# A decoder layer in one launch: the high parts of queries and keys stored once in DRAM, and the clearing of a scratch tensor moved to another stage and queue

## The diff under test

The DRAM images of the stacks hold two slots (high, low) instead of three. Each half of the rows of a stack is read by two loads instead of one: the queries take slots 0 and 1 from (high, low) and slot 2 from high; the keys take slots 1 and 2 from (high, low) and slot 0 from high. A step has four stack writes instead of six and eight stack loads instead of four; the bytes read stay the same. The zeros of the expert rows are written from SyncE's queue at the end of each step of cross-attention, and no longer from ScalarE's queue in self-attention. SyncE waits for them at the end of cross-attention.

```diff
+PARTS = 2
 (self_attention, SyncE)
-            def parts_out(b, kind, parts, order, done):
-                for slot, part in enumerate(order):
-                    image = stacks_dram[b.par, kind][:, HD * slot:HD * slot + HD, :].rearrange("c d (s t) -> (d s) c t", t=N)
+            def parts_out(b, kind, parts, done):
+                for part in range(PARTS):
+                    image = stacks_dram[b.par, kind][:, HD * part:HD * part + HD, :].rearrange("c d (s t) -> (d s) c t", t=N)
                     sp.dma_start(image, parts[:, part].bitcast(F32)).then_inc(done[b.par], 16)
...
-                    sp.wait_ge(q_out[l.par], 16 * SLOTS * (l.n // 2 + 1))
-                    sp.wait_ge(k_out[l.par], 16 * SLOTS * (l.n // 2 + 1))
-                    for kind, stack in ((0, q_stack), (1, k_stack)):
+                    sp.wait_ge(q_out[l.par], 16 * PARTS * (l.n // 2 + 1))
+                    sp.wait_ge(k_out[l.par], 16 * PARTS * (l.n // 2 + 1))
+                    for kind, stack, both, again in ((0, q_stack, 0, PARTS), (1, k_stack, 1, 0)):
                         for c in range(2):
-                            sp.dma_start(stack[l.n % STACKS][SIDE * c:SIDE * c + ROWS].rearrange("r s t -> r (s t)").bitcast(F32),
-                                         stacks_dram[l.par, kind, c]).then_inc(stack_in[l.n % STACKS], 16)
+                            for slot, parts in ((both, PARTS), (again, 1)):
+                                row = SIDE * c + HD * slot
+                                sp.dma_start(stack[l.n % STACKS][row:row + HD * parts].rearrange("r s t -> r (s t)").bitcast(F32),
+                                             stacks_dram[l.par, kind, c, 0:HD * parts]).then_inc(stack_in[l.n % STACKS], 16)
...
-                    parts_out(p, 0, q_hl, (0, 1, 0), q_out)
+                    parts_out(p, 0, q_hl, q_out)
                     sp.wait_ge(read[BANK["KT"]], use(i, "KT"))
-                    parts_out(p, 1, k_hl, (0, 0, 1), k_out)
+                    parts_out(p, 1, k_hl, k_out)
...
 (self_attention, ScalarE)
-                if s.inside():
-                    if s.n == 0:
-                        act.wait_ge(rows_zero, 1)
-                    act.dma_start(expert_rows.rearrange("(k p) d -> p k d", p=P)[:, s.n * CLEAR:(s.n + 1) * CLEAR, :],
-                                  no_rows[:].unsqueeze(1).broadcast_to([P, CLEAR, D])).then_inc(rows_cleared, 16)
...
 (cross_attention, SyncE, at the end of a step)
                 if (i + 2).inside():
                     load_context(i + 2)
+                if i.inside():
+                    if i.static and i.n == 0:
+                        sp.wait_ge(rows_zero, 1)
+                    sp.dma_start(expert_rows.rearrange("(k p) d -> p k d", p=P)[:, bass.ds(i.n * CLEAR, CLEAR), :],
+                                 no_rows[:].unsqueeze(1).broadcast_to([P, CLEAR, D])).then_inc(rows_cleared, 16)
...
 (layer)
-    stacks = dram("stacks", (2, 2, KC, SLOTS * HD, HALF * N))
+    stacks = dram("stacks", (2, 2, KC, PARTS * HD, HALF * N))
```

More of the change, by code:

```diff
@@ L170, in heads_of, with self_attention @@
         return heads_dram.rearrange("(h d) (r w) -> h r d w", h=H, w=HD)
-def self_attention(nc, a, heads_dram, stacks_dram, ident, expert_rows, w_sgu, w_sdn, w_cross, low, bridge):
+def self_attention(nc, a, heads_dram, stacks_dram, ident, w_sgu, w_sdn, w_cross, low, bridge):
     pipe = Pipeline(-2, 2, 2, NB + 1, [("MT1", 1, -1), ("QK0", 0, 2), ("QK1", 1, 2), ("V", 0, 2), ("MT0", 1, 0),
@@ L219, in self_attention @@
         w_raw = in_space(4096, KC * 3 * D).rearrange("p (c n) -> p c n", c=KC)
-        no_rows = sb("no_rows", [D])
         s_raw = [sb(f"s_raw{p}", [512]) for p in range(2)]
@@ L233, in self_attention @@
         tables_in = sem("tables_in")
-        rows_zero = sem("rows_zero")
-        rows_cleared = sem("rows_cleared")
         weights_hi = sem("weights_hi")
@@ L394, in step @@
                     if p.n >= 2:
-                        sp.wait_ge(stack_in[(p - 2).n % STACKS], 64 * ((p - 2).n // STACKS + 1))
-                    parts_out(p, 0, q_hl, (0, 1, 0), q_out)
+                        sp.wait_ge(stack_in[(p - 2).n % STACKS], 128 * ((p - 2).n // STACKS + 1))
+                    parts_out(p, 0, q_hl, q_out)
                     sp.wait_ge(read[BANK["KT"]], use(i, "KT"))
-                    parts_out(p, 1, k_hl, (0, 0, 1), k_out)
+                    parts_out(p, 1, k_hl, k_out)
                 j = i.n - S_FIRST
@@ L405, in _ @@
             pipe.steps(sp, step)
-            sp.wait_ge(rows_cleared, 16 * NB)
         @block.tensor
@@ L430, in scores @@
                     if n == 0:
-                        pe.wait_ge(stack_in[s.n % STACKS], 64 * (s.n // STACKS + 1))
+                        pe.wait_ge(stack_in[s.n % STACKS], 128 * (s.n // STACKS + 1))
                     if H * s.n + n >= SCORES:
@@ L637, in step @@
                         if p.n >= 1:
-                            act.wait_ge(q_out[(p - 1).par], 16 * SLOTS * ((p - 1).n // 2 + 1))
+                            act.wait_ge(q_out[(p - 1).par], 16 * PARTS * ((p - 1).n // 2 + 1))
                         hi_of(i, "QT", q_hl, q_hi)
                         if p.n >= 1:
-                            act.wait_ge(k_out[(p - 1).par], 16 * SLOTS * ((p - 1).n // 2 + 1))
+                            act.wait_ge(k_out[(p - 1).par], 16 * PARTS * ((p - 1).n // 2 + 1))
                         hi_of(i, "KT", k_hl, k_hi)
@@ L775, in _ @@
         def _(pool):
-            pool.memset(no_rows[:], 0.0).then_inc(rows_zero, 1)
             for p in range(STACKS):
@@ L847, in __init__, with cross_attention @@
         self.hid_lo = ctx.enter_context(nc.semaphore("hid_lo"))
-def cross_attention(nc, a, heads_dram, x2_all, x2T_hl, logits, ident, w_cross, places, shared, bridge):
+def cross_attention(nc, a, heads_dram, expert_rows, x2_all, x2T_hl, logits, ident, w_cross, places, shared, bridge):
     pipe = Pipeline(-1, 2, 14, NB + 1, [("XQ", 2, -1), ("PJ", 3, 0), ("AT", 1, 1), ("S2", 5, -1), ("X2T", 4, -2), ("XV", 7, -1),
@@ L937, in cross_attention @@
         routed = sem("c_routed")
+        rows_zero = sem("rows_zero")
+        rows_cleared = sem("rows_cleared")
+        no_rows = sb("no_rows", [D])
         heads_in_dram = bridge.heads_of(heads_dram)
@@ L990, in step @@
                     load_context(i + 2)
+                if i.inside():
[3 more added lines that the diff above has]
+                                 no_rows[:].unsqueeze(1).broadcast_to([P, CLEAR, D])).then_inc(rows_cleared, 16)
             pipe.steps(sp, step)
+            sp.wait_ge(rows_cleared, 16 * NB)
             sp.wait_ge(x2_out, 16 * NB)
@@ L1432, in step @@
                     context_lo(s)
+            pool.memset(no_rows[:], 0.0).then_inc(rows_zero, 1)
             pipe.steps(pool, step)
@@ L2184, in layer @@
         bridge = Bridge(nc, ctx, w_dn.rearrange("p e r n -> p (e r n)"), w_cross)
-        self_attention(nc, a, heads, stacks, ident, xs, w_sgu, w_sdn, w_cross, low, bridge)
+        self_attention(nc, a, heads, stacks, ident, w_sgu, w_sdn, w_cross, low, bridge)
         logits = sb("logits", [TILES, NR])
@@ L2189, in layer @@
         shared = Hidden(nc, ctx, places.hid, w_sgu)
-        cross_attention(nc, a, heads, x2_all, x2T_hl, logits, ident, w_cross, places, shared, bridge)
+        cross_attention(nc, a, heads, xs, x2_all, x2T_hl, logits, ident, w_cross, places, shared, bridge)
         back_end(nc, a, logits, x2_all, x2T_hl, w_sgu, w_sdn, w_cross, w_dn, places, shared, xs, ys, out, ident)
```

## The program it belongs to

```python
def reference(x, ctx_1024, ...):
    x = _layernorm(x + _L0_attn_ref(x, qkv_w, qkv_b, proj_w, proj_b))
    x = _layernorm(x + _L0_xattn_ref(x, ctx_1024, Wq, bq, Wk, bk, Wv, bv))
    x = _layernorm(x + _L0_ffn_ref(x, gate_w, w_gate_up, w_down, ...))
    return x

# self-attention, for each of 16 sequences
q = q * cos + _rotate_half(q) * sin
k = k * cos + _rotate_half(k) * sin
attn = softmax(einsum('abhqd,abhkd->abhqk', q, k) * hd ** -0.5)
out = einsum('abhqk,bhkd->abhqd', attn, v)
```

## Where the time went without the edit

| what | value |
|---|---|
| median of three runs | 959.24 us (952.53 to 969.18) |
| the profiled execution's own time | 961.0 us |
| span of the profile | 959.2 us, 19423 instructions |
| TensorE busy | 823.9 us, 86% |
| VectorE busy | 630.3 us, 66% |
| ScalarE busy | 465.3 us, 49% |
| GpSimd busy | 404.7 us, 42% |
| DMA | 162.65 MB, mean 170 GB/s |
| self-attention in steady state | roughly 96 to 336 us |
| cross-attention in steady state | roughly 430 to 576 us |

### One profiled run, no edit

The page is one execution under the profiler, slowest core; times in us unless marked ns, Lnnn a source line. Parts: engine busy times, 40 slices in busy tenths (PEclk is TensorE's granted clock), DMA queues, the critical chain, the costliest instruction groups (busy, mean ns, idle before and its releaser), DMA issues. The chain is left out here.

```text
span 959.2 us, 19423 instructions
## 1 busy us (share of the span) xinstructions
PE 823.9 (86%) x6018; PEld 673.9 (70%) x6019; DVE 630.3 (66%) x1473; ACT 465.3 (49%) x1104; POOL 404.7 (42%) x424
## 2 busy tenths in 40 slices
PE   3489788988898978699999998799979999999993
PEld 2366555655566644488898886588769999988883
DVE  5357686776786754167776776666637777838886
ACT  1125466665565657255666554235425455523443
POOL 3442243343343300467777761077740000057773
PEclk9677899899898979799999999799989999999997
DMA  2758998999999892556666631257644555534642
GB/s 77 188 147 216 254 230 217 230 235 267 260 230 218 206 260 78 94 107 140 146 144 139 148 122 66 94 198 254 225 142 146 158 171 169 163 94 133 198 131 89
DMA packets 194516, 162.65 MB, mean 170 GB/s; under 512 B 82576, under 2 KB 179472, under 8 KB 191376
## 3 DMA queue, kind: packets, MB, share of 16 engines
q1 hardware_dynamic: 177808, 134.50, 54.6%
q0 software_dynamic: 6144, 16.79, 5.4%
q10 hardware_dynamic: 10496, 10.49, 3.2%
HBM read 81.91 MB, written 75.37 MB: 164 GB/s over the span
## 5 line engine op out<-in xcount | busy, mean ns | idle before, releaser
L754 DVE TENSOR_REDUCE neg_m<-ps_s 128x2 f32<-128x512 f32 x256 | 164.2, 686 | 66.2 <-PE ps_s L444 66.1
L618 ACT ACTIVATE probs<-ps_t 128x512 f32<-128x512 f32 x256 | 139.9, 600 | 67.9 <-PE ps_t L450 65.1
L444 PE MATMUL ps_s<-k_stack,q_stack 48*128 48x256 f32 x512 | 111.3, 336 | 48.9 <-DMA q_stack<-m_rows 24.2
L444 PEld LDWEIGHTS ps_s<-k_stack,q_stack 48*128 48x128 f32 x512 | 78.2, 208 | 101.4 <-issue 72.5
L111 PE MATMUL ps_f<-w_cross,w_sgu 128*128 128x512 f32 x552 | 133.6, 392 | 0.6 <-issue 0.6
L2142 POOL DMA_INDIRECT w_gu<-expert_outputs,pos x64 | 65.0, 1015 | 155.3 <-DMA expert_outputs<-low 136.8
L111 PEld LDWEIGHTS ps_f<-w_cross,w_sgu 128*128 128x128 f32 x552 | 100.9, 189 | 19.8 <-issue 0.7
L450 PE MATMUL ps_t<-q_stack,k_stack 49*128 49x256 f32 x512 | 112.2, 339 | 2.3 <-ACT probs L618 2.3
L111 PE MATMUL ps_g<-w_qkv,x_hl 128*128 128x512 f32 (+1 forms) x384 | 98.6, 411 | 16.8 <-DVE w_qkv L680 11.8
L793 POOL TENSOR_TENSOR w_dn<-w_dn 128x512 f32<-128x512 f32 x32 | 40.7, 1272 | 139.8 <-DVE w_dn L702 139.8
L111 PEld LDWEIGHTS ps_g<-w_qkv,x_hl 128*128 128x128 f32 x384 | 71.5, 230 | 30.5 <-DVE w_qkv L680 11.5
(11 more groups left out here) (209 smaller groups left out, 1648.5 us busy)
## 6 DMA issues: line engine op xcount, KB each, us to landing
stacks<-q_hl SPq DMA_DIRECT2D x48, 256.0 KB, 4.6
stacks<-k_hl SPq DMA_DIRECT2D x48, 256.0 KB, 4.6
q_stack<-stacks SPq DMA_DIRECT2D x32, 384.0 KB, 5.9
k_stack<-stacks SPq DMA_DIRECT2D x32, 384.0 KB, 9.3
expert_rows<-no_rows ACTq DMA_DIRECT2D x16, 640.0 KB, 4.7
low<-expert_rows SPq DMA_DIRECT2D x79, 128.0 KB, 2.1
expert_outputs<-low SPq DMA_DIRECT2D x79, 128.0 KB, 1.8
x2T_parts<-x_hl SPq DMA_DIRECT2D x32, 256.0 KB, 2.3
```

The source lines that it names most:

```text
L444: by_query = pe.matmul(ps_s[(H * s.n + n) % SCORES][:, k * N:(k + 1) * N], q[q_rows, slab, k * P:(k + 1) * P], kk[q_rows, slab, :], start= ...
L618: act.activation(probs[:, n % RING], ps_t[n % 2].rearrange("p (t q) -> p t q", t=TT), ACT.Exp).then_inc(exp_done, 1)
L754: dve.tensor_reduce(neg_m[c][:, :, row], ps_s[(H * s.n + n) % SCORES].rearrange("p (t k) -> p t k", t=TT), AX.X, ALU.max, negate=True).the ...
```

## Forecast, written ahead of the run

Self-attention was taken as near its DMA limit, with only what TensorE waits for on the path; cross-attention's DMA engines had room. Sum: 959 - 15 - 6 + 2 = 940 us, 8 times in 10 between 918 and 960 us.

## On the chip

Change in run time: -3.3%.

The kernel after takes 930.76 us (median of 4 runs, 924.04 to 934.44) against 962.34 us for the kernel before in the same comparison: a ratio of 0.9667, 95% interval 0.9617 to 0.9716. It is 31.6 us faster. The spans of the two profiles, 930.3 and 959.2 us, differ by 28.9 us.

What follows compares the result with a forecast made beforehand.

Steps and rivals of the forecast that it cites:

- the 92 to 97% share of the DMA engines: Self-attention, windows from 144 to 288 us: DMA engines busy 92 to 97%, so a stage of about 300 us near its limit.
- 31 us of DMA time for the clears and 25 for the third writes: Self-attention: 16 clears (10.5 MB) and 32 stack writes (8.4 MB) leave, some 55 us of full DMA time.
- TensorE's stops: 15 us forecast: Self-attention, ahead of the score matmuls: 15 of the 20.5 us of stops ending with the maxima's load come back.
- The clock: 6 us forecast: Self-attention: TensorE, with fewer stops, is granted a clock above 0.9, about 6 us more gained.
- Cross-attention: 2 us forecast: Cross-attention: the clear adds about 2 us of DMA time to a 12 us step; 2 us lost on the whole stage.
- The strongest case for a slower kernel: Clear on SyncE's queue delays 16 cross-attention steps by 2 us, late maxima return only 10: 980 us; slower by over 2%: 0.09.
- The extra issues: Self-attention: four more load issues in each step, same bytes read; no term in the sum, late maxima in the slower case.

## Afterwards

### Why the prediction was right in direction and range, and short in size

**The main cause.** The change took 18.9 MB of writes out of self-attention, most of all from the start of its steps. There the parts of queries and keys are written to DRAM, and they must have landed before the next sequence's stacks can be loaded on the same queue. The time from the first of these writes to the first of these loads fell from 9.50 to 5.65 us, and a step, one sequence of the pipeline, from 20.42 to 17.92 us. With the clear moved to cross-attention alone the kernel was 20.3 us faster (ratio 0.9775, 0.9707 to 0.9843), with the stacks changed alone 13.1 us (0.989, 0.9811 to 0.997); the whole change gave 31.6 us (0.9667, 0.9617 to 0.9716). With the whole change, but the third part still written to a slot that no load waits for, the kernel took 940.52 us, as with the clear moved alone (942.68 us): so the gain of the stacks came from making fewer writes, and not from a shorter wait of the loads for them.

**The place counted beside the bytes.** The prediction took the 92 to 97% share of the DMA engines as the sign of a stage near its limit, in which any DMA time that leaves helps. This step was half wrong. With the clear merely shifted from the start to the middle of the same step, the kernel was 15.3 us faster (0.9832, 0.9766 to 0.9899), and a second clear added in the middle cost 9.0 us by the medians (1.0073, 1.0027 to 1.0119). So by the medians the larger part of the 20.3 us that the clear cost came from where it stood; the share is known only roughly, as the intervals reach from some 10 to 23 us for the shift and from 15 to 28 us for the move. At the start of the step the clear ran beside the stack writes. These took 4.6 us to land before, 3.9 us with the clear in the middle, 3.5 us with the clear moved out alone and 2.8 us after the whole change. The Trainium skill's page "DMA: Bandwidth & Descriptors", section "Queues, rings and completion order", says that a DMA engine takes turns between the queue rows that have work for it, a packet at a time. The trace agrees that far that a clear on ScalarE's queue slowed writes on SyncE's, 4.6 us with it and 3.5 without; that the turns go by packets no run here shows.

**DMA time was not time of the kernel.** The prediction counted 31 us of DMA time for the clears and 25 for the third writes, some 55 in all, and rightly did not book it as gain: the kernel gained 31.6 us.

**TensorE's stops: 15 us forecast, 19.3 us measured.** The prediction took only the 20.5 us of stops that a row put down to the load of the score maxima, and expected 15 of them back. For the same matmuls TensorE's idle time fell from 32.8 to 13.5 us, so the term was too small in sum, and it was composed wrongly: the stops named after the maxima gave back 8.0 us (20.5 to 12.5), about half of what was forecast, and the 11.2 us named after ScalarE's exponentials, which it put at nothing, gave back 10.9. That the sum came near is in part luck. The exponentials did not become faster. ScalarE had been waiting, 19.2 us in all, for pieces of the weights of later parts of the layer, whose loads SyncE issues right behind the stack writes, and after the change it waited 0.8 us. So the row named the right engine, and the cause lay one wait further back, on the queue that the change relieved. The name of the maxima is less certain: the view of the stack loads lists the same eight stops as waits of TensorE's weight loads for them (24.2 us).

**The clock: 6 us forecast, 8.7 us measured.** TensorE, which stopped less, was granted 0.97 instead of 0.91 over the stretch, and the same work took 198.5 instead of 207.2 us of busy time. After a stop of 2.4 us the kernel before worked at a clock of 0.85, 0.50 and 0.80 in the next three windows of 2 us. The direction and the kind of this term were right; that the stops alone moved the clock was not tested by itself.

**Cross-attention: 2 us forecast, none measured.** The stage took 213.1 us before and 212.8 us with 640 KB more in each step, its DMA share rising from 0.52 to 0.67. The strongest case for a slower kernel was that the clear delays the next loads of heads by 2 us in each step. These loads did land later, 4.7 us after their issue in the median (402 to 532 us) instead of 3.8 us (430 to 560 us before), but the stops of TensorE's matmuls in the same two stretches stayed at 4.5 us.

**The extra issues** were put at nothing in the sum, and nothing was seen: with the clear moved, one or two loads for each stack half gave 942.68 and 942.82 us, each known to some microseconds.

Of the forecast 940 us the measured 930.76 us lies 9 us away, inside 918 to 960; nearly all of the distance is the two terms on TensorE and the one on cross-attention (4.3, 2.7 and 2.3 us by the two profiles).

What stays open: why a transfer in the middle of the step costs less is only argued. The kernel before moved 357 to 376 GB/s at a DMA share of 1.04 to 1.08 while its writes and the clear ran, and 147 to 180 GB/s at a share of 0.92 to 1.13 later in the step, after stack loads and head writes were issued; this may leave room that another queue can fill. It was not tried whether the third writes, put behind the loads instead of ahead of them, would be cheap too. And the rows do not tell which of the stack loads and the maxima lands last at the start of a step. Both were still awaited there when the next writes and the clear had begun (from 194.2 us on in one step, where TensorE stood until 196.6 us), so a part of the gain may lie in their landing earlier, and not in the shorter way from write to load.

### What to carry to other kernels

Where a pipeline sends data through DRAM and back on one queue, look at the head of that round trip first, at what is issued ahead of it or beside it on other queues. Bulk traffic that nobody waits for cost most there: shifting 640 KB in each step to the middle of the step gave 15.3 us, and moving them to a stage bound by another engine 20.3 us. A busy share of the DMA engines near 100% does not say that they can carry no more; add a transfer and see what it costs (here 9.0 us for 10.5 MB, at a share that was 0.95 before). And add up a wait over all the releasers that the rows name, and follow a named engine back to what it waited for itself: a late transfer on the same queue stood behind most of the 11.2 us that were named after ScalarE.

### What the runs showed of the hardware that was not expected

- The DMA engines showed a share of 0.95 at 241 GB/s in self-attention (96 to 304 us) and, with a second clear in each step, 0.98 at 259 GB/s: 10.5 MB more, which at the rate of the first clears are 31 us of all engines, cost 9.0 us by the medians.
- At about the same share, near 1, the engines moved 357 to 376 GB/s in windows of 2 us with stack writes and a clear, and 147 to 180 GB/s in windows with stack loads and head writes.
- SyncE's own time to issue grew under load. One stack write of the queries took 382 ns at least and up to 2612 ns to issue before, and the six writes of a round 5.4 us (median, first to last); after the change the four took 2.1 us. With three writes for each kind but no clear beside them the six took 3.6 us.
- Two loads of 32 and 16 rows in place of one of 48 rows changed the kernel's time by nothing that the noise of some microseconds lets one see (942.82 and 942.68 us).
